# Linear attention on one Trainium2 core: a chunk of 128 tokens as one causal triangle in place of two of 64

## Chip, cores and metric

The kernel runs on one core of a Trainium2 chip. What is measured is the device time of one execution in microseconds (us); lower is better. The engines are named as in the profile: PE (TensorE matmuls), PEld (TensorE weight loads), DVE (VectorE), ACT (ScalarE), POOL (GpSimd), SP (SyncE).

## What is computed

The reference is a two-layer network on 2 sequences of 2048 tokens with 128 features. Only its first block, a causal linear attention with 16 heads of 8 features, is touched by the change. Cut to that:

```python
phi_q = elu(x @ Wq.T) + 1;  phi_k = elu(x @ Wk.T) + 1;  V = x @ Wv.T     # split into 16 heads of 8
mask = tril(ones(128, 128))
def step(carry, (q, k, v)):                          # one chunk of 128 tokens
    S, z = carry
    A = einsum('bhid,bhjd->bhij', q, k) * mask
    num = einsum('bhij,bhjd->bhid', A, v) + einsum('bhid,bhde->bhie', q, S)
    den = sum(A, -1) + einsum('bhid,bhd->bhi', q, z) + 1e-5
    return (S + k^T v, z + sum(k)), num / den
y = outs @ Wo.T + bo;   x = layernorm(x + y)
```

Behind it stand an int8 feed-forward layer whose scale is the largest |x| of all tokens, an LSTM-like recurrence and a mixture of experts, each with its layer norm.

## The kernel before

The program is written by hand for each engine; every order of instructions is a Python loop over one engine, and engines wait for each other by counting semaphores. The 4096 tokens are 8 tiles of 512, a tile is 4 chunks of 128, so there are 32 chunks, c = 0 to 31, with n = c mod 4. All of the attention comes first (about the first 184 us); the int8 layer can begin only when the largest |x| of all tokens is known, so nothing of the later layers covers a delay of the attention.

A chunk is handled in the kernel before as two halves of 64 queries. In a half h the two blocks of 32 keys on the diagonal are multiplied with the queries from that block to the end of the half: spans of 64 and 32 columns (`spans`, L359). The names and lines, in the order in which PE takes them for chunk c (L1809):

- `sums_turned(c-1)` (L1792) turns the previous chunk's sums `numT` by two transposes into bank 7, which the output projection shares; so it waits for `yattn_ready`, for DVE to have read the previous projection.
- `from_state(c)` (L1765) multiplies the queries with the carried state into `ps_numT`, two matmuls of 128 columns.
- `attend(c)` (L1776), once for each half: masked scores times the values, 8 matmuls each of 36 value columns (4 heads of 8 values and a one, which gives the denominator). It waits for `masked`.
- `from_first_half(c)` (L1771): for the second half's queries the first half's keys count whole, so their k-v sums (`kv_own[:, 0]`) are multiplied with those 64 queries, two matmuls of 64 columns.
- `attn_transposed(c-1)` (L1801), then for n = 0 `project_v`, for n = 3 `x_transposed`.
- `score(c+1)` (L1731): queries times keys, 16 matmuls of 32 rows into four PSUM banks, four at a time, one in each quarter of the array's rows.
- `out_project(c-1)` (L1805), then `key_values(c+1)` (L1747): the k-v sums of the first half (`k_first`, which has the second half's rows zero) and of the whole chunk (`k_tok`). Behind these come, for n = 0, 1 and 2, `project_q`, `project_k` and `k_transposed` of the next tile.

An f32 matmul of this program shows as two matmul instructions in the trace, so 16 matmuls are 32 instructions.

On DVE (L1235) a chunk is `normalise(c-1)` (`den`, `rden`, `attn`), for n = 1 `front_q` and for n = 2 `front_k` (`exp_k`, `kT`), `add_state(c)`, `mask(c+1)` (L1146), `residual` (L1187: `y_attn` and its statistics), `keep_values(c+1)` (L1153), and for n = 0 `attn_spread` and `largest` over an earlier tile. `mask` multiplies all scores of a chunk, in PSUM, by ones and zeros and writes them to SBUF. `residual` behind it writes `y_attn` and raises `yattn_ready`, for which PE's `sums_turned` waits. POOL sets buffers to zero at the start, splits keys by heads (`split_heads`, L886) and makes `xT_lo` (`x_low`, L850), for which the projections wait. The projections are each three fp32r matmuls of 512 columns.

Of the kernel before, what the change touches and what calls it, by code (L numbers as in the profile page):

```python
# [12 lines left out]
P = 128  # L13
# [9 lines left out]
def build_program(nc, x_in, Wq, Wk, Wv, Wo, bo, W8, w8_scale, ffn_bias, Wgates, gate_bias,  # L23
# [34 lines left out]
    with ExitStack() as ctx:  # L58
# [11 lines left out]
        HALF = CHUNK // 2  # L70
        SCORES = 2 * (HALF + 32)
        causal = sb("causal", [P, HALF])
        causal_half = sb("causal_half", [P, SCORES])
# [54 lines left out]
        k_first = [sb1(f"k_first{p}", [P, SUB, P]) for p in range(2)]  # L128
# [6 lines left out]
        kv_own = sb1("kv_own", [P, 2, QUADS, 64])  # L135
# [78 lines left out]
        ps_kv = pb[4][:, 0:2 * HEADS * DV].rearrange("p (h c) -> p h c", h=2)  # L214
# [31 lines left out]
        def ramp(recur, emit, begin, quantise=None, behind=lambda t, step: None, up_first=lambda: None):  # L246
# [69 lines left out]
            "q_ready k_ps expk_ready expk_min k_ready v_ps v_ready ktok_ps ktok_ready kfirst_zero kheads_p "  # L316
# [42 lines left out]
        def spans(h):  # L359

            return (2 * h, SCORES // 2 * h, HALF), (2 * h + 1, SCORES // 2 * h + HALF, 32)
# [102 lines left out]
        def _(act):  # L464
# [46 lines left out]
            def front_ktok(t, p):  # L511
                act.wait_ge(s["ktok_ps"], t + 1)
                if t > 1:
                    act.wait_ge(s["kv_ps"], SUB * (t - 1))
                else:
                    act.wait_ge(s["kfirst_zero"], p + 1)
                nc.scalar.activation(k_tok[p][:].rearrange("p s d -> p (s d)"), ps_proj[:], ACT.Copy)\
                  .then_inc(s["ktok_ready"], 1)
                nc.scalar.activation(k_first[p][0:HALF].rearrange("p s d -> p (s d)"), ps_proj[0:HALF, :], ACT.Copy)\
                  .then_inc(s["ktok_ready"], 1)  # L520

            def own_values(t, p, b):

                if b == 0:
                    act.wait_ge(s["v_ready"], t + 1)
                    if t > 1:
                        act.wait_ge(s["attn_num_ps"], 2 * SUB * (t - 1))
                    else:
                        act.wait_ge(s["vown_set"], 5 * (p + 1))
# [11 lines left out]
            def chunk_sums(c):  # L541
                act.wait_ge(s["state_used"], c + 1)
# [277 lines left out]
        def _(pool):  # L820
# [20 lines left out]
            for r in range(4):  # L841
                part = causal[32 * r:32 * r + 32, :]
                nc.gpsimd.affine_select(out=part, in_=part, compare_op=ALU.is_ge, fill=0.0, base=0,
                                        pattern=[[1, HALF]], channel_multiplier=-1).then_inc(s["span_set"], 1)
# [12 lines left out]
            def attention_zeros(p):  # L857
                nc.gpsimd.memset(k_first[p][:], 0.0).then_inc(s["kfirst_zero"], 1)
# [10 lines left out]
            nc.gpsimd.memset(k_first[0][:], 0.0).then_inc(s["kfirst_zero"], 1)  # L869
# [4 lines left out]
            nc.gpsimd.memset(kv_own[:], 0.0).then_inc(s["state_zero"], 1)  # L874
            pool.wait_ge(s["state_zero"], 4)
# [210 lines left out]
        def _(dve):  # L1086
# [16 lines left out]
            def parameters():  # L1103
                dve.wait_ge(s["wl_cols"], 16 * 6)
                nc.vector.tensor_scalar(gate_bh[:], gate_b[:, 0:3], 0.5, None, ALU.mult).then_inc(s["gate_bh_ready"], 1)
                dve.wait_ge(s["state_zero"], 5)
# [32 lines left out]
            def causal_spans():  # L1139
                dve.wait_ge(s["span_set"], 4)  # L1140
                for h in range(2):
                    for _, at, span in spans(h):
                        nc.vector.tensor_copy(causal_half[:, at:at + span], causal[:, 0:span]).then_inc(s["causal_set"], 1)
                dve.wait_ge(s["causal_set"], 4)

            def mask(c):  # L1146
                dve.wait_ge(s["score_ps"], c + 1)
                if c > 0:
                    dve.wait_ge(s["attn_num_ps"], 2 * c)
                nc.vector.tensor_tensor(scores[:], ps_scores, causal_half[:].unsqueeze(1).to_broadcast([P, QUADS, SCORES]),  # L1150
                                        ALU.mult).then_inc(s["masked"], 1)

            def keep_values(c):  # L1153

                dve.wait_ge(s["kv_ps"], c + 1)
                if c > 0:
                    dve.wait_ge(s["state_used"], c)
                    dve.wait_ge(s["state_ready"], c)
                for h in range(2):
                    nc.vector.tensor_tensor(kv_own[:, h, :, 0:QV].rearrange("p g (r d) -> p g r d", r=4),  # L1160
                                            ps_kv[:, h, :].rearrange("p (g r d) -> p g r d", g=QUADS, r=4), own_head,
                                            ALU.mult).then_inc(s["kv_own_ready"], 1)

            def add_state(c):
                dve.wait_ge(s["kv_own_ready"], 2 * c + 2)
                dve.wait_ge(s["state_used"], c)
                dve.wait_ge(s["state_ready"], c)
                nc.vector.tensor_tensor(state[:, (c + 1) % 2, :, 0:QV], state[:, state_slot(c), :, 0:QV],
                                        kv_own[:, 1, :, 0:QV], ALU.add).then_inc(s["state_ready"], 1)
# [65 lines left out]
            def attn_tile(t, p):  # L1235
                for n in range(SUB):
# [19 lines left out]
                    if more:  # L1256
                        keep_values(c + 1)
# [867 lines left out]
```

## Time and profile before

| | us |
|---|---|
| median of 3 runs (lowest, highest) | 537.06 (536.48, 537.79) |
| the profiled execution, its own time | 536.67 |
| its span, first to last instruction | 534.8 |
| PE busy, share of the span | 491.7, 92% |
| PEld | 395.7, 74% |
| DVE | 399.2, 75% |
| ACT | 323.0, 60% |
| POOL | 306.2, 57% |
| mean granted TensorE clock | 0.983 of 2.4 GHz |

The span is what the trace covers; the profiled execution's time is 1.9 us longer than its span. Busy shares are of the whole span, so they mix the attention with the later layers. A busy PE is a PE with some instruction in its pipe, not one at its peak. A row of the timeline gives the start, the length (merged over the instructions counted behind the x), the engine, line and operation, and in brackets how long the engine sat idle ahead of it and for whom.

### The profile page before, as it was taken

What the parts mean: (1) busy time and instruction counts of PE and PEld (TensorE: products, weight loads), DVE (VectorE), ACT (ScalarE), POOL (GpSimd) and SP (SyncE); (2) the same over time, 40 slices, a digit from 0 to 9 for tenths busy, and PEclk for the clock granted to TensorE, in tenths of its full rate; (3) what the DMA queues carried; (4) which work ended last, traced back from release to release, by engine and by line L of the source; (5) the groups of instructions that cost most, each with busy time, mean ns of one, the idle gap of its engine ahead of it and who ended that gap; (6) DMA issues with size and microseconds to landing.
All of it is one profiled execution on the core that took longest, in us unless ns stands there. A gap on an engine that the chain in (4) does not pass through costs nothing. (4 is left out here: it accounts for less than half of the span.)

```text
span 534.8 us, 12718 instructions
## 1 busy us (share of the span) xinstructions
PE 491.7 (92%) x4315; PEld 395.7 (74%) x4315; DVE 399.2 (75%) x1110; ACT 323.0 (60%) x710; POOL 306.2 (57%) x419
## 2 busy tenths in 40 slices
PE   7899999999999797799999899999999999999994
PEld 6788888888888574577777677777677777777783
DVE  4467587687686776786797897797887886888685
ACT  4555675675672235457757757757757757756553
POOL 6946264364374113376577676676676676657563
PEclk9999999999999679999999999999999999999998
DMA  5700000000000000000000000000000000000001
GB/s 136 178 23 19 5 22 9 17 21 3 4 3 2 0 2 1 2 0 0 2 2 1 20 1 2 20 2 0 20 2 2 20 0 2 21 1 1 21 0 40
DMA packets 15077, 8.36 MB, mean 16 GB/s; under 512 B 1603, under 2 KB 15014, under 8 KB 15014
## 3 DMA queue, kind: packets, MB, share of 16 engines
q1 hardware_dynamic: 15014, 7.56, 5.4%
q8 instruction: 34, 0.56, 0.4%
q14 instruction: 29, 0.24, 0.1%
HBM read 5.46 MB, written 2.10 MB: 14 GB/s over the span
## 5 line engine op out<-in xcount | busy, mean ns | idle before, releaser
L1041 POOL TENSOR_TENSOR hid_lo<-hid,hid_hi 128x512 fp32r<-128x512 f32 (+1 forms) x111 | 143.8, 1296 | 97.1 <-ACT hid_hi L732 93.9
L1546 DVE TENSOR_TENSOR gu<-bank0to,w_bc 128x512 f32<-128x512 f32 x88 | 60.7, 689 | 31.5 <-PE bank0to L1672 29.7
L1668 PE MATMUL bank0to<-x3T_hi,w_hi 128*128 128x512 f32 (+1 forms) x192 | 78.5, 409 | 0.0
L1672 PE MATMUL bank0to<-x3T_lo,w_hi 128*128 128x512 f32 (+1 forms) x192 | 75.9, 395 | 0.1
L1669 PE MATMUL bank0to<-x3T_hi,w_lo 128*128 128x512 f32 (+1 forms) x192 | 75.7, 394 | 0.0
L732 ACT ACTIVATE hid_hi<-hid 128x512 fp32r<-128x512 f32 (+1 forms) x112 | 69.9, 624 | 7.3 <-DVE hid L1554 6.0
L1150 DVE TENSOR_TENSOR scores<-bank0to,causal_half 128x768 f32<-128x768 f32 x32 | 30.6, 957 | 42.5 <-PE bank0to L1742 42.4
L1550 DVE TENSOR_TENSOR hid<-gu,bank0to 128x512 f32<-128x512 f32 x64 | 44.0, 688 | 20.5 <-ACT bank0to L721 18.8
L721 ACT ACTIVATE bank0to<-bank0to 128x512 f32<-128x512 f32 x64 | 37.6, 587 | 29.5 <-PE bank0to L1672 29.4
L1668 PE MATMUL bank<-hid_hi,w_hi 128*128 128x512 f32 (+1 forms) x112 | 44.8, 400 | 0.0
L1672 PE MATMUL bank<-hid_lo,w_hi 128*128 128x512 f32 (+1 forms) x112 | 44.4, 396 | 0.1
L1669 PE MATMUL bank<-hid_hi,w_lo 128*128 128x512 f32 (+1 forms) x112 | 44.3, 395 | 0.0
L1672 PEld LDWEIGHTS bank0to<-x3T_lo,w_hi 128*128 128x128 f32 (+1 forms) x192 | 35.8, 187 | 9.3 <-DVE x3T_lo L1476 0.5
L1669 PEld LDWEIGHTS bank0to<-x3T_hi,w_lo 128*128 128x128 f32 (+1 forms) x192 | 36.0, 187 | 7.4
L1668 PEld LDWEIGHTS bank0to<-x3T_hi,w_hi 128*128 128x128 f32 (+1 forms) x192 | 35.9, 187 | 7.5 <-ACT x3T_hi L700 0.2
L531 ACT ACTIVATE v_own<-v_tok 32x128 f32<-32x128 f32 x120 | 38.0, 317 | 2.8
L1742 PE MATMUL bank0to<-qT,k_heads 32*128 32x64 f32 (+1 forms) x1024 | 35.0, 273 | 0.3 <-POOL k_heads L892 0.3
L1742 PEld LDWEIGHTS bank0to<-qT,k_heads 32*128 32x128 f32 x1024 | 31.5, 186 | 4.6 <-issue 1.0
L1000 POOL TENSOR_TENSOR rstd<-var_eps,minus_half 128x4 f32<-128x4 f32 x27 | 29.3, 1085 | 4.3 <-POOL minus L997 0.4
L1786 PE MATMUL bank<-scores,v_own 128*36 128x64 f32 (+1 forms) x1024 | 30.0, 213 | 0.0
L1786 PEld LDWEIGHTS bank<-scores,v_own 128*36 128x36 f32 x1024 | 26.4, 117 | 4.7 <-issue 0.3
L900 POOL TENSOR_SCALAR a_var<-a_mv 128x4 f32<-128x4 f32 x7 | 1.4, 197 | 46.4 <-DVE a_mv L1204 46.4
(264 smaller groups left out, 1194.6 us busy)
## 6 DMA issues: line engine op xcount, KB each, us to landing
x_cur<-in_L_attn_x_dram SPq DMA_DIRECT2D x8, 256.0 KB, 2.8
out_dram<-x SPq DMA_DIRECT2D x7, 256.0 KB, 2.3
w_ff<-in_L_ffn_W_dram SPq DMA_DIRECT2D x2, 704.0 KB, 6.1
w_ff<-in_L_ffn_W_dram SPq DMA_DIRECT2D x8, 88.0 KB, 4.7
w_ff<-in_L_ffn_Ws_dram SPq DMA_DIRECT2D x2, 176.0 KB, 6.8
w_nat<-in_L_attn_W_dram SPq DMA_DIRECT2D x1, 256.0 KB, 3.4
out_dram<-x SPq DMA_DIRECT2D x2, 128.0 KB, 1.8
w_raw<-in_L_ffn_weight_int_dram SPq DMA_DIRECT2D x1, 128.0 KB, 4.2
```

The lines of the kernel that those rows point to most:

```text
L531: nc.scalar.activation(v_own[p][32 * r:32 * r + 32, :, QUADS * b:QUADS * (b + 1), r, 0:D], v_tok[p][32 * b:32 * b + 32, :, r::4, 0:D], ACT ...
L721: nc.scalar.activation(ps_g[j % 3][:], ps_g[j % 3][:], ACT.Silu).then_inc(s["silu_ready"], 1)
L732: nc.scalar.activation(hid_hi[b][0:m], hid[b][0:m], ACT.Copy).then_inc(s["hi_ready"], 1)
L1041: nc.gpsimd.tensor_tensor(hid_lo[b][0:m], hid[b][0:m], hid_hi[b][0:m].bitcast(F32), ALU.subtract)\
L1150: nc.vector.tensor_tensor(scores[:], ps_scores, causal_half[:].unsqueeze(1).to_broadcast([P, QUADS, SCORES]), ALU.mult).then_inc(s["masked ...
L1546: nc.vector.tensor_tensor(gu[j % 2][:], ps_u[j % 2][:], w_bc[p][:], ALU.mult)\
L1550: nc.vector.tensor_tensor(hid[b][:], gu[j % 2][:], ps_g[j % 3][:], ALU.mult)\
L1668: nc.tensor.matmul(o, w1, x_hi, start=first, stop=False)
L1669: nc.tensor.matmul(o, w0, x_hi, start=False, stop=False)
L1672: return nc.tensor.matmul(o, w1, x_lo, start=False, stop=last)
L1742: ins = nc.tensor.matmul(ps_scores[:, g, at:at + span], k_heads[p][rows, 4 * n + b, :, :].rearrange("p r j -> p (r j)"), qT[p][rows, end - ...
L1786: ins = nc.tensor.matmul(ps_numT[rows, end - size:end], v_own[p][:, n, QUADS * b + g, :, :].rearrange("p r d -> p (r d)"), scores[:, g, at ...
```

## The change

A chunk is one triangle. The four blocks of 32 keys are multiplied with the queries from that block to the end of the chunk, spans of 128, 96, 64 and 32 columns, 320 for each of the four groups of heads in place of 192. The k-v sums of the first half, the buffer `k_first`, its copy on ACT and its zeros on POOL, the two matmuls of `key_values` and the two of `from_first_half`, and one of the two products of `keep_values` fall away. `kv_own` has no gaps any more and needs no zeros, and the last chunk's k-v sums are no longer kept. In the last block of `attend` one matmul takes 64 value columns in place of 36, so that it closes the accumulation. The waits that counted two `attend` or two `kv_own` steps a chunk count one; `state_used` is raised by `from_state`, and ACT's copy of the sums waits for `attend`.

```diff
-        SCORES = 2 * (HALF + 32)
-        causal = sb("causal", [P, HALF])
+        SCORES = sum(CHUNK - 32 * b for b in range(4))
+        causal = sb("causal", [P, CHUNK])
...
-        k_first = [sb1(f"k_first{p}", [P, SUB, P]) for p in range(2)]
...
-        kv_own = sb1("kv_own", [P, 2, QUADS, 64])
+        kv_own = sb1("kv_own", [P, QUADS, QV])
...
-        def spans(h):
-
-            return (2 * h, SCORES // 2 * h, HALF), (2 * h + 1, SCORES // 2 * h + HALF, 32)
+        SPANS = []
+
+        for b in range(4):
+            SPANS.append((sum(size for _, size in SPANS), CHUNK - 32 * b))
...
-                nc.scalar.activation(k_first[p][0:HALF].rearrange("p s d -> p (s d)"), ps_proj[0:HALF, :], ACT.Copy)\
-                  .then_inc(s["ktok_ready"], 1)
...
             def attention_zeros(p):
-                nc.gpsimd.memset(k_first[p][:], 0.0).then_inc(s["kfirst_zero"], 1)
...
-            nc.gpsimd.memset(k_first[0][:], 0.0).then_inc(s["kfirst_zero"], 1)
...
-            nc.gpsimd.memset(kv_own[:], 0.0).then_inc(s["state_zero"], 1)
...
-                nc.vector.tensor_tensor(scores[:], ps_scores, causal_half[:].unsqueeze(1).to_broadcast([P, QUADS, SCORES]),
+                nc.vector.tensor_tensor(scores[:], ps_scores, causal_spans[:].unsqueeze(1).to_broadcast([P, QUADS, SCORES]),
                                         ALU.mult).then_inc(s["masked"], 1)
...
-                for h in range(2):
-                    nc.vector.tensor_tensor(kv_own[:, h, :, 0:QV].rearrange("p g (r d) -> p g r d", r=4),
-                                            ps_kv[:, h, :].rearrange("p (g r d) -> p g r d", g=QUADS, r=4), own_head,
-                                            ALU.mult).then_inc(s["kv_own_ready"], 1)
+                nc.vector.tensor_tensor(kv_own[:].rearrange("p g (r d) -> p g r d", r=4),
+                                        ps_kv.rearrange("p (g r d) -> p g r d", g=QUADS, r=4), own_head,
+                                        ALU.mult).then_inc(s["kv_own_ready"], 1)
...
-                    if more:
+                    if c + 2 < NC:
                         keep_values(c + 1)
...
+                end = CHUNK * (n + 1)
+                for b, (at, span) in enumerate(SPANS):
+                    for g in range(QUADS):
+                        rows = slice(32 * g, 32 * g + 32)
+                        ins = nc.tensor.matmul(ps_scores[:, g, at:at + span],
+                                               k_heads[p][rows, 4 * n + b, :, :].rearrange("p r j -> p (r j)"),
+                                               qT[p][rows, end - span:end], start=True, stop=True)
...
-            def from_first_half(c, n, p):
-
-                pe.wait_ge(s["kv_own_ready"], 2 * c + 2)
-                sums_times_q(kv_own[:, 0], n, p, HALF, False, True).then_inc(s["state_used"], 1)
...
+                for b, (at, size) in enumerate(SPANS):
...
                     for g in range(QUADS):
-                        rows = slice(64 * (g % 2), 64 * (g % 2) + QV)
-                        end = CHUNK * (g // 2) + HALF * (h + 1)
...
+                        closes = b == 3 and g > 1
+                        cols = 64 if closes and g == 2 else QV
+                        end = CHUNK * (g // 2 + 1)
```

The order of what remains is the same on every engine. On PE this is one chunk from `attend` to the output projection, before (matmuls as weight columns x moving columns):

```order
L1786 MATMUL bank<-scores,v_own 36x64 x4
L1786 MATMUL bank<-scores,v_own 36x32 x4
L1786 MATMUL bank<-scores,v_own 36x64 x4
L1786 MATMUL bank<-scores,v_own 36x32 x4
L1759 MATMUL bank<-qT,kv_own 100x64 x2
L1664 MATMUL bank<-ident,attn 128x128
L1742 MATMUL bank0to<-qT,k_heads 128x64 x4
L1742 MATMUL bank0to<-qT,k_heads 128x32 x4
L1742 MATMUL bank0to<-qT,k_heads 128x64 x4
L1742 MATMUL bank0to<-qT,k_heads 128x32 x4
L1807 MATMUL bank<-wT,attnT 128x128
```

and the same piece with the change, whose lines are shifted by up to 19:

```order
L1767 MATMUL bank<-scores,v_own 36x128 x4
L1767 MATMUL bank<-scores,v_own 36x96 x4
L1767 MATMUL bank<-scores,v_own 36x64 x4
L1767 MATMUL bank<-scores,v_own 36x32 x2
L1767 MATMUL bank<-scores,v_own 64x32
L1767 MATMUL bank<-scores,v_own 36x32
L1651 MATMUL bank<-ident,attn 128x128
L1728 MATMUL bank0to<-qT,k_heads 128x128 x4
L1728 MATMUL bank0to<-qT,k_heads 128x96 x4
L1728 MATMUL bank0to<-qT,k_heads 128x64 x4
L1728 MATMUL bank0to<-qT,k_heads 128x32 x4
L1789 MATMUL bank<-wT,attnT 128x128
```

Of these, `from_first_half` (`kv_own`) is gone, and `attend` (`v_own`) and `score` (`k_heads`) have as many matmuls with more columns.

On DVE, from `add_state` of a chunk to the normalising of it, before:

```order
L1168 TENSOR_TENSOR state<-state,kv_own 128x4x36
L1150 TENSOR_TENSOR scores<-bank0to,causal_half 128x768
L1193 TENSOR_TENSOR y_attn<-bank,x_bo 128x128
L1197 BN_STATS a_stats<-y_attn 128x6
L1160 TENSOR_TENSOR kv_own<-bank,head_of 128x4x36 x2
L1176 TENSOR_SCALAR den<-bank 128x16
```

and with the change, from the mask on:

```order
L1141 TENSOR_TENSOR scores<-bank0to,causal_spans 128x1280
L1180 TENSOR_TENSOR y_attn<-bank,x_bo 128x128
L1184 BN_STATS a_stats<-y_attn 128x6
L1148 TENSOR_TENSOR kv_own<-bank,head_of 128x144
L1163 TENSOR_SCALAR den<-bank 128x16
```

The mask has 1280 elements a partition in place of 768, and one product with `head_of` is left of two.

## Rows read from the trace of the kernel before

**Rows 1.** The page, busy time of each engine, share of the span, instructions.

```profile
PE 491.7 (92%) x4315; PEld 395.7 (74%) x4315; DVE 399.2 (75%) x1110; ACT 323.0 (60%) x710; POOL 306.2 (57%) x419
```

**Rows 2.** All instructions of the line of the mask: ns least/median/most, starts, shape.

```profile
L1150 DVE TENSOR_TENSOR scores<-bank0to,causal_half x32: 950/958/959, 16.1 to 173.5; 128x768 f32<-128x768 f32 x32
```

**Rows 3.** Waits from 20 to 185 us: us in total, times, longest.

```profile
PE bank L1664 <- DVE y_attn L1193: 6.6, 16, 1.1
```

**Rows 4.** Timeline of chunk 28 (no projections in it), PE and DVE.

```profile
156.52 0.92 PE L1786 MATMUL bank<-scores,v_own 128*36 128x64 f32 x32
...
157.37 0.56 PE L1759 MATMUL bank<-qT,kv_own 128*100 128x64 f32 x4
...
157.77 0.28 PE L1664 MATMUL bank<-ident,attn 128*128 128x128 f32 x1
...
157.97 1.09 PE L1742 MATMUL bank0to<-qT,k_heads 32*128 32x64 f32 x32
...
159.14 0.96 DVE L1150 TENSOR_TENSOR scores<-bank0to,causal_half 128x768 f32<-128x768 f32 x1 [1.70 <-PE bank0to L1742]
...
160.01 0.28 DVE L1193 TENSOR_TENSOR y_attn<-bank,x_bo 128x128 f32<-128x128 f32 x1
...
160.44 0.36 PE L1664 MATMUL bank<-ident,numT 100*128 100x100 f32 x2 [0.46 <-DVE y_attn L1193]
...
161.17 0.31 PE L1786 MATMUL bank<-scores,v_own 128*36 128x64 f32 x4
```

**Rows 5.** Timeline of chunk 13 (n = 1), the piece with late `attn`.

```profile
83.17 0.96 DVE L1150 TENSOR_TENSOR scores<-bank0to,causal_half 128x768 f32<-128x768 f32 x1 [2.74 <-PE bank0to L1742]
...
85.26 0.92 PE L1786 MATMUL bank<-scores,v_own 128*36 128x64 f32 x32
...
86.34 0.29 DVE L1183 TENSOR_TENSOR attn<-bank,rden 128x128 f32<-128x128 f32 x1
...
86.69 0.33 PE L1664 MATMUL bank<-ident,attn 128*128 128x128 f32 x1
...
86.94 1.09 PE L1742 MATMUL bank0to<-qT,k_heads 32*128 32x64 f32 x32
```

**Rows 6.** Timeline of chunk 14 (n = 2), where DVE comes late to the mask.

```profile
91.65 1.09 PE L1742 MATMUL bank0to<-qT,k_heads 32*128 32x64 f32 x32
...
92.99 0.95 DVE L1150 TENSOR_TENSOR scores<-bank0to,causal_half 128x768 f32<-128x768 f32 x1
```

**Rows 7.** DVE by line and shape: busy us, mean ns of one, idle before.

```profile
L1550 DVE TENSOR_TENSOR hid<-gu,bank0to 128x512 f32<-128x512 f32 x64 | 44.0, 688 | 20.5 <-ACT bank0to L721 18.8
...
L1160 DVE TENSOR_TENSOR kv_own<-bank,head_of 128x144 f32<-128x144 f32 x64 | 16.2, 295 | 0.3 <-PE bank L1753 0.3
```

**Rows 8.** Timeline of the weight loads of chunk 28.

```profile
157.97 0.98 PEld L1742 LDWEIGHTS bank0to<-qT,k_heads 32*128 32x128 f32 x32
159.00 0.30 PEld L1807 LDWEIGHTS bank<-wT,attnT 128*128 128x128 f32 x2
```

**Rows 9.** Timeline of the start, PE.

```profile
14.83 1.09 PE L1742 MATMUL bank0to<-qT,k_heads 32*128 32x64 f32 x32 [0.30 <-POOL k_heads L892]
...
22.94 0.47 PE L1668 MATMUL bank<-xT_hi,wT_hi 128*128 128x512 f32 x1 [0.75 <-POOL xT_lo L854]
```

**Rows 10.** Timeline of the start, POOL.

```profile
10.04 0.53 POOL L869 MEMSET k_first<- 128x512 f32 x1
...
12.07 0.74 POOL L874 MEMSET kv_own<- 128x512 f32 x1
...
17.80 0.52 POOL L858 MEMSET k_first<- 128x512 f32 x1
```

**Rows 11.** Busy us (instructions) of PE, PEld, DVE, ACT, POOL in a stretch, granted clock, DMA.

```profile
175.70:179.10 3.40, 3.40 (x43) 3.07 (x42) 3.16 (x13) 0.00 (x0) 0.77 (x1) 0.51 0.00 0
```

**Rows 12.** Timeline of PE at the last chunk.

```profile
175.58 0.42 PE L1664 MATMUL bank<-ident,numT 100*128 100x100 f32 x2 [1.12 <-DVE y_attn L1193]
...
178.26 0.93 PE L1759 MATMUL bank<-qT,kv_own 128*100 128x64 f32 x4
```

More of the change, by code:

```diff
@@ L1137, in first_heads, with mask_spans @@
                                             in_quad[:, r:r + 1], None, ALU.mult).then_inc(s["kheads_p"], 1)
[L1139 removed]
+            def mask_spans():
                 dve.wait_ge(s["span_set"], 4)
[L1141 to L1143 removed]
+                for at, span in SPANS:
+                    nc.vector.tensor_copy(causal_spans[:, at:at + span], causal[:, 0:span]).then_inc(s["causal_set"], 1)
                 dve.wait_ge(s["causal_set"], 4)
@@ L1736, in score @@
                 pe.wait_ge(s["masked"], c)
-                for h in range(2):
-                    end = CHUNK * n + HALF * (h + 1)
-                    for b, at, span in spans(h):
-                        for g in range(QUADS):
-                            rows = slice(32 * g, 32 * g + 32)
-                            ins = nc.tensor.matmul(ps_scores[:, g, at:at + span],
-                                                   k_heads[p][rows, 4 * n + b, :, :].rearrange("p r j -> p (r j)"),
-                                                   qT[p][rows, end - span:end], start=True, stop=True)
+                end = CHUNK * (n + 1)
[5 more added lines that the diff above has]
+                                               qT[p][rows, end - span:end], start=True, stop=True)
                 ins.then_inc(s["score_ps"], 1)
@@ L1748, in key_values @@
                 if n == 0:
-                    pe.wait_ge(s["ktok_ready"], 2 * (t + 1))
+                    pe.wait_ge(s["ktok_ready"], t + 1)
                     pe.wait_ge(s["v_ready"], t + 1)
-                pe.wait_ge(s["kv_own_ready"], 2 * c)
-                for h, keys in enumerate((k_first, k_tok)):
-                    ins = nc.tensor.matmul(ps_kv[:, h, :], keys[p][:, n, :],
-                                           v_tok[p][:, n, :, :].rearrange("p h d -> p (h d)"), start=True, stop=True)
-                ins.then_inc(s["kv_ps"], 1)
-            def sums_times_q(sums, n, p, at, first, last):
-                for pair in range(2):
-                    ins = nc.tensor.matmul(ps_numT[0:64 + QV, CHUNK * pair + at:CHUNK * (pair + 1)],
-                                           sums[:, 2 * pair:2 * pair + 2, :].rearrange("p g d -> p (g d)")[:, 0:64 + QV],
-                                           qT[p][:, CHUNK * n + at:CHUNK * (n + 1)], start=(first and pair == 0),
-                                           stop=(last and pair == 1))
-                return ins
+                pe.wait_ge(s["kv_own_ready"], c)
+                nc.tensor.matmul(ps_kv, k_tok[p][:, n, :], v_tok[p][:, n, :, :].rearrange("p h d -> p (h d)"),
+                                 start=True, stop=True).then_inc(s["kv_ps"], 1)
             def from_state(c, n, p):
@@ L1816, in attn_tile @@
                     from_state(c, n, p)
-                    attend(c, n, p, t, 0)
-                    attend(c, n, p, t, 1)
-                    from_first_half(c, n, p)
+                    attend(c, n, p, t)
                     if c > 0:
```

62 lines of the change are left out of this document (30 added, 32 removed).

## The prediction

> **What bounds the kernel now.** The busy times come first: PE 92% of the span, PEld 74%, DVE 75% [rows 1]. That looks like a kernel bound by PE, but it mixes stages. The 32 masks start between 16.1 and 173.5 us [rows 2], so the part that the change touches is 31 periods of 157.4 / 31 = 5.08 us, one a chunk. The list of waits is read next, for that part: PE stood still 16 times, 6.6 us together, ahead of the transposes of the sums, for `y_attn` [rows 3]. A PE that waits at the same place in chunk after chunk is not the bound there. The timeline of a chunk then shows the loop [rows 4]. `attend` starts at 156.52; `from_first_half` 0.85 later; `attn_transposed` 0.40 later; `score` 0.20 later; the mask 1.17 later; it lasts 0.96; and 1.07 after its end the next `attend` starts, at 161.17. That is 4.65 us, with no slack. In the last 1.07 lie `y_attn` (160.01 to 160.29), `sums_turned` at 160.44 after 0.46 of idle PE, and `from_state`. What PE does between `score` and `sums_turned` (the output projection, both products of `key_values`) is over before `y_attn` is; it costs nothing. So the loop is PE from `attend` to `score`, then DVE's mask and `y_attn`, then PE again.
>
> The chunks with projections are the same loop with more of PE between `attend` and `score` (n = 0, 3), and with two small delays. For n = 1 `attn` ends at 86.63, so that `score` starts 1.68 after `attend` (85.26 to 86.94) and not 1.45 [rows 4, 5]. For n = 2 DVE still has `kT` and the state to do, and the mask starts 0.25 after the end of the scores, not 0.08 [rows 4, 6].
>
> **The change part by part.** The sum is made against the profiled execution's 536.67 us, which lies 0.39 below the median of the runs, 537.06. A difference of 0.2%, 1.1 us, is about what a measurement of this kernel can tell from none.
>
> *Mask.* 512 elements take 688 ns, 768 take 958 [rows 2, 7], which is 1.05 ns for each further element; 512 more are +0.54 us. Nothing covers it. Masks 2 to 31 are 30 x 0.54 = +16.2. Masks 0 and 1 fall in the start, below.
>
> *`attend`.* As many matmuls, two at a time, but 80 columns in the mean in place of 48. 128 columns take 0.11 us: of the output projection's two weight loads of 0.19, merged 0.30 long, the second starts 0.11 after the first, behind 128 columns [rows 4, 8]. That is 0.86 ns a column. The 16 pairs of a chunk had 16 x 48 = 768 columns, 0.66 of the 0.85 seen; they get 1280, +0.44. If the pairs of 32 columns are paced by their 36 weight columns, it is 4 x (0.110 + 0.083 + 0.055 + 0.031) less 8 x (0.055 + 0.031), +0.43. I take 0.44, which leaves little for the one wide load.
>
> *`from_first_half`.* It leaves the loop with its 0.40 [rows 4]. The step from `attend`'s narrow matmuls to whole-array ones stays, now ahead of `attn_transposed`; and where that stands alone `score` follows 0.25 after it, not 0.20 [rows 4, 5]. PE's share is thus +0.44 - 0.40 + 0.05 = +0.09, times 30 = +2.7.
>
> *`score`.* Here the columns are free. The 32 loads are eight steps of four; they take 0.98, the last one 0.19, so a step is 0.79 / 7 = 0.113 [rows 8], the time of 128 weight columns, though half of the steps carry 64 columns (0.055) and half 32 (0.027). 128 columns need 0.110, still under the load. So 0; the upper bound, if the added columns show, is 2 x 128 columns = +0.22 a chunk. The page "TensorE: Matmul & The Clock Gate" of the Trainium skill (section "Part 3: Packing small matmuls — row/col tiling") says that a load overlaps with running matmuls only where its row group is another one. By that a wide block would wait for its own row group, and the upper bound would be the forecast. The output projection's second load runs under the first matmul of the same rows [rows 8], so I do not follow it.
>
> *`key_values`, `keep_values`, ACT's copy.* The first saves PE two instructions that lie inside its wait: 0. Where that cover is thin (n = 0 and 1, with a projection behind, the step from mask to `attend` is 1.13 [rows 5], not 1.07), the longer mask makes `y_attn` the last: -0.05 x 14 = -0.7. One product with `head_of` fewer saves DVE 0.29 at most, 0.22 in sequence. In the n = 1 chunks from 9 on, six, `attn` is no longer late: 1.68 becomes 1.45 + 0.09 = 1.54, which against the +0.09 already counted is -0.23 x 6 = -1.4. In the five n = 2 chunks from 10 to 26 DVE is no longer late: -0.17 x 5 = -0.9. ACT's copy of `k_first` is behind no one: 0.
>
> *Start.* POOL loses three fills: 0.53 and 0.74 ahead of the key split, for whose result the first scores waited 0.30, and 0.52 more ahead of `xT_lo`, for which PE waited 0.75 [rows 9, 10]. Without waits PE would reach that projection at 22.94 - 0.75 - 0.30, less two products of `key_values` at 0.25, plus 0.09: 21.5, and `xT_lo` is 1.8 us earlier, so not late. Gain 1.4. Both ends: 0.8 if POOL stays late, 2.4 if the first mask's chain shrinks too. At the end of the stage nothing is gained: `attend` and `from_first_half` change places in length.
>
> Sum: 16.2 + 2.7 - 0.7 - 1.4 - 0.9 - 1.4 = +14.5, so 536.7 + 14.5 = **551.2 us**; 2.7% above the profiled execution.
>
> **The rivals.** *A: the scores grow by their columns.* The waits of a quarter of the rows for itself add 0.22 x 31 = +6.8: 558.0. For it: no row shows 128 columns in such a step. Against it: the even 0.113 [rows 8].
>
> *B: the clock falls.* PE's wait ahead of `sums_turned` grows from 0.46 by the mask's 0.54 and the missing 0.25 of `key_values` to 1.25. Once now PE waits 1.12 there, at 175.58 [rows 12], and the granted clock of the stretch behind it is 0.51, the 1.2 GHz level [rows 11]; from `sums_turned` to the end of `attend` then takes 2.68 (175.58 to 178.26), where chunk 28 needs 160.44 to 161.17 and 0.85, 1.58. Each fall costs 1.1; one in every tile is +8.8: 560. Against it: `attend` keeps PE at work longer between the waits, and in the same place the stage now bears 0.46 without a fall.
>
> *C: PE is the bound after all, and the kernel gets faster.* If PE reached `sums_turned` later than `y_attn`, the mask would be free and PE's own sum would count: -0.40 + 0.05 + 0.44 - 0.25 = -0.16 a chunk, x 32 = -5.1, and -1.4 at the start: 530.2. It decides from the point where 0.54 of mask fits into PE's work behind `score`. The busy shares speak for it; the page "Perfetto Trace Analysis" of the Trainium skill (section "Identifying the Most-Contended Engine") says to relieve the engine with the highest occupancy first, which would be PE here. Against it: the idle 0.46 at that very place [rows 4], and 16 such waits [rows 3].
>
> *D: the change does little*, because a wait that I have not seen fills in. Then the time stays near 537; the order of the new program shows the 1280-element mask ahead of `y_attn`, so I give it almost nothing.
>
> **How the numbers follow.** Forecast 0.70, A 0.11, B 0.12, C 0.05, D 0.02. The range reaches from 547.0 (PE's share 0 in place of +2.7, the start a further 1 us better, a little to spare) to 558.0, A's time; it holds the forecast, A's lower half and a few falls of B, and leaves out C, D and the worst of B. Faster by over 0.2%: 0.05. Within 0.2%: 0.02. Slower: 0.93.
>
> **What would show it.** In the changed profile the mask should last 1.49 to 1.50 us, 32 times; `attend` to `attn_transposed` some 1.3 us and from there 0.25 to `score`; the loads of `score` 0.98 as now; PE idle ahead of `sums_turned` in nearly every chunk, 1.2 us in the last tile; and the masks from the first to the last spread over about 157.4 + 15 us. `score` at 1.2 would mean A, a granted clock under 1 between 20 and 185 us would mean B. If the mask were at 1.49 and the stage no longer, the loop above is not the one that binds, and the prediction is wrong at its root.

## The result and the profile after

The changed kernel took 551.43 us (median of 4 runs, 549.75 to 555.0) beside 536.77 (4 runs, 536.21 to 537.79): 1.0284 times the kernel before, 95% interval 1.026 to 1.0308. The profiled execution took 555.0, with a span of 553.0. A later measurement, on another chip, gave 554.99 (6 runs, 550.62 to 556.86) beside 537.33, 1.0346 [1.0316, 1.0377]. So the forecast of 551.2 met the first median and lies 3.8 under the second. All ten runs lie in the range, in the order of their mean clocks, as told below. A run more than 1.5% above the fastest of its own kernel counts as slow and stands outside every ratio; among the runs of this document that is one, of the sixth experiment.

The page of the changed kernel, its busy times:

```profile
PE 491.2 (89%) x4123; PEld 392.0 (71%) x4123; DVE 408.4 (74%) x1077; ACT 319.0 (58%) x702; POOL 304.1 (55%) x416
```

Against [rows 1] PE's busy time is the same, though 192 matmul instructions are gone and the span is 18 us longer. Nothing in this row tells that the kernel got slower. The mask's own line does (ns least/median/most, starts):

```profile
L1141 DVE TENSOR_TENSOR scores<-bank0to,causal_spans x32: 1491/1491/1493, 15.2 to 190.5; 128x1280 f32<-128x1280 f32 x32
```

The mask grew by 0.533, from 0.958 [rows 2], and the masks are spread over 175.3 us in place of 157.4: +17.9. The wait that answers to [rows 3], from 20 to 185 us (us in total, times, longest):

```profile
PE bank L1651 <- DVE y_attn L1180: 22.6, 28, 1.2
```

PE now waits in nearly every chunk. The timeline of chunk 27, which has no projections, answers to [rows 4] (the same place, called chunk 28 there after its mask):

```profile
171.38 1.36 PE L1767 MATMUL bank<-scores,v_own 128*36 128x128 f32 x32
...
172.68 0.33 PE L1651 MATMUL bank<-ident,attn 128*128 128x128 f32 x1
172.93 0.98 PEld L1728 LDWEIGHTS bank0to<-qT,k_heads 32*128 32x128 f32 x32
172.93 1.09 PE L1728 MATMUL bank0to<-qT,k_heads 32*128 32x128 f32 x32
...
174.09 1.49 DVE L1141 TENSOR_TENSOR scores<-bank0to,causal_spans 128x1280 f32<-128x1280 f32 x1 [1.49 <-PE bank0to L1728]
...
175.50 0.28 DVE L1180 TENSOR_TENSOR y_attn<-bank,x_bo 128x128 f32<-128x128 f32 x1
...
175.93 0.36 PE L1651 MATMUL bank<-ident,numT 100*128 100x100 f32 x2 [1.24 <-DVE y_attn L1180]
...
176.78 0.63 PE L1767 MATMUL bank<-scores,v_own 128*36 128x128 f32 x8
```

From `attend` to `attend` it is 5.40, with 1.20 from the mask's end to `attend`. The usual plain chunk, one without projections, has 5.28, with 1.07 there, as the chunk ahead of this one; where the 0.12 comes from is open. `attend` to the scores is 1.55 (before 1.45), the scores to the mask 1.16, and the scores themselves are what they were, 1.09 for the matmuls and 0.98 for the loads [rows 8], with blocks of 128 columns in them. Of chunks 21 and 22 (n = 1 and 2), the pieces that answer to [rows 5, 6]:

```profile
138.37 1.36 PE L1767 MATMUL bank<-scores,v_own 128*36 128x128 f32 x32
...
139.93 1.09 PE L1728 MATMUL bank0to<-qT,k_heads 32*128 32x128 f32 x32
...
143.65 1.36 PE L1767 MATMUL bank<-scores,v_own 128*36 128x128 f32 x32
...
145.20 1.09 PE L1728 MATMUL bank0to<-qT,k_heads 32*128 32x128 f32 x32
...
146.36 1.49 DVE L1141 TENSOR_TENSOR scores<-bank0to,causal_spans 128x1280 f32<-128x1280 f32 x1 [0.35 <-PE bank0to L1728]
```

From `attend` to `attend` 5.28 (138.37 to 143.65). With n = 1 the scores start 1.56 after `attend` (1.68 before): `attn` is in time. With n = 2 the mask starts 1.16 after the scores' start, as anywhere (1.34 before): DVE is in time.

Two chunks of this execution are longer than the others. Here is PE around 61 us, and then the granted clock of that stretch, of a second like it among the masks, and of two behind the attention (the busy times of PE, PEld, DVE, ACT, POOL, then the clock):

```profile
60.98 0.36 PE L1651 MATMUL bank<-ident,numT 100*128 100x100 f32 x2 [1.24 <-DVE y_attn L1180]
...
62.09 2.46 PE L1767 MATMUL bank<-scores,v_own 128*36 128x128 f32 x32
64.48 0.39 PE L1651 MATMUL bank<-ident,attn 128*128 128x128 f32 x1
```

```profile
61.20:64.70 3.50, 3.50 (x39) 3.08 (x38) 1.10 (x5) 0.33 (x2) 0.00 (x0) 0.51 0.00 0
85.10:88.50 3.40, 3.40 (x38) 3.04 (x37) 1.20 (x6) 0.34 (x1) 0.00 (x0) 0.51 0.02 5
221.00:224.60 3.60, 3.37 (x13) 2.48 (x13) 1.81 (x5) 3.06 (x8) 0.63 (x1) 0.59 0.00 0
245.00:248.50 3.50, 3.50 (x13) 2.63 (x11) 1.73 (x3) 1.77 (x4) 2.86 (x3) 0.58 0.00 0
```

PE waits 1.24 and then works at 0.51, the 1.2 GHz level. Such a stretch is called a fall below. From `sums_turned` to `attn_transposed` it takes 3.50 (60.98 to 64.48), and 3.61 in the second stretch, where a plain chunk needs 0.73 [rows 4] + 1.30 = 2.03. That is some 1.5 a fall, 3.0 for both, and 17.9 - 3.0 = 14.9 is left for the loop. The two falls behind the attention lie in work that the change does not touch.

### The profile page after: what moved, and what is told of

It is laid out like the page before. It is cut to its first block and busy times, and to the rows that moved or that the text cites. A ratio compares the mean times of both kernels' runs of the same rounds, so it can differ in the third digit from the quotient of the medians.

```text
span 553.0 us, 12280 instructions
## 1 busy us (share of the span) xinstructions
PE 491.2 (89%) x4123; PEld 392.0 (71%) x4123; DVE 408.4 (74%) x1077; ACT 319.0 (58%) x702; POOL 304.1 (55%) x416
## 5 line engine op out<-in xcount | busy, mean ns | idle before, releaser
L1141 DVE TENSOR_TENSOR scores<-bank0to,causal_spans 128x1280 f32<-128x1280 f32 x32 | 47.7, 1492 | 51.4 <-PE bank0to L1728 51.2
L1767 PE MATMUL bank<-scores,v_own 128*36 128x128 f32 (+4 forms) x1024 | 46.5, 246 | 0.0
L1767 PEld LDWEIGHTS bank<-scores,v_own 128*36 128x36 f32 (+1 forms) x1024 | 42.6, 120 | 5.0 <-issue 0.5
L539 ACT ACTIVATE numT<-bank 100x256 f32<-100x256 f32 x32 | 12.3, 383 | 49.3 <-PE bank L1767 49.3
L1728 PE MATMUL bank0to<-qT,k_heads 32*128 32x128 f32 (+3 forms) x1024 | 35.0, 273 | 0.1
L1651 PE MATMUL bank<-ident,numT 100*128 100x100 f32 x64 | 11.8, 267 | 25.8 <-DVE y_attn L1180 25.8
```

The source lines that it names most:

```text
L1141: nc.vector.tensor_tensor(scores[:], ps_scores, causal_spans[:].unsqueeze(1).to_broadcast([P, QUADS, SCORES]), ALU.mult).then_inc(s["maske ...
L1728: ins = nc.tensor.matmul(ps_scores[:, g, at:at + span], k_heads[p][rows, 4 * n + b, :, :].rearrange("p r j -> p (r j)"), qT[p][rows, end - ...
L1767: ins = nc.tensor.matmul(ps_numT[64 * (g % 2):64 * (g % 2) + cols, end - size:end], v_own[p][:, n, :, :, :].rearrange("p q r d -> p (q r d ...
```

## The experiments

Times are medians; the kernel before took 537.25 on the chip of the first four, 536.73 on that of the next four and 537.33 on that of the last four.

### Which part of the change costs

**The mask alone** (`e1_mask_768`). The changed kernel, with a mask of the first 192 columns in place of 320; the other scores stay zero, so a part of the attention is left out.

```diff
-                nc.vector.tensor_tensor(scores[:], ps_scores, causal_spans[:]...
+                nc.vector.tensor_tensor(scores[:, :, 0:192], ps_scores[:, :, 0:192], causal_spans[:, 0:192]...
```

> The changed kernel with the mask over the first 192 of the 320 columns of each group only, 768 elements a partition as before; the other scores are left at zero, so part of the attention is left out. Matmuls, their columns and their order are those of the changed kernel. The loop theory (mask, y_attn, sums_turned, from_state, attend, score in a ring without slack): the mask falls from 1.49 to 0.96 us and each of 30 periods with it, 30 x 0.53 = 16 us, so 535 us (533 to 537), and the ring of the last tile is 4.75 us in place of 5.28. Rival C (PE is the bound): within 1 us of 551. Rival A (the scores grew by their columns): about 544, as the other 7 us stay with the scores.

535.83 us, 0.998 [0.9962, 0.9998]. PE and DVE around chunk 26:

```profile
150.89 1.36 PE L1770 MATMUL bank<-scores,v_own 128*36 128x128 f32 x32
...
153.60 0.96 DVE L1143 TENSOR_TENSOR scores<-bank0to,causal_spans 128x768 f32<-128x768 f32 x1 [0.32 <-PE bank0to L1731]
...
154.90 0.36 PE L1654 MATMUL bank<-ident,numT 100*128 100x100 f32 x2 [0.27 <-DVE y_attn L1183]
...
155.63 1.36 PE L1770 MATMUL bank<-scores,v_own 128*36 128x128 f32 x32
```

PE does all the work of the triangle, and with the old mask's length the chunk is 4.74, 0.54 less than 5.28. The mask's length is the loss: 551.43 - 535.83 = 15.6. The long waits of PE go with it, and so may the falls that follow them, so the 15.6 is the loop and what hangs on it.

**`from_first_half` alone** (`e4_before_no_first_half`). The kernel before without it: the second half's queries get nothing from the first half's keys.

```diff
-                    from_first_half(c, n, p)
...
-                act.wait_ge(s["state_used"], c + 1)
+                act.wait_ge(s["attn_num_ps"], 2 * c + 2)
```

> The kernel before without from_first_half, so the first half's keys are left out of the second half's sums; key_values and keep_values stay. Loop theory: this PE work lies in the ring, so each period loses 0.40 less the 0.05 of the step into attn_transposed, save six chunks where attn is late anyway: 25 x 0.35 = -9, 528 us (526 to 530), with 1.05 to 1.10 us from attend to score in the last tile in place of 1.45. If the mask alone sets the pace: within 1 us of 537.

530.39 us, 0.9892 [0.9857, 0.9927]. Chunk 27, behind the projections' last n = 2 chunk:

```profile
147.62 1.09 PE L1742 MATMUL bank0to<-qT,k_heads 32*128 32x64 f32 x32
...
149.28 0.95 DVE L1150 TENSOR_TENSOR scores<-bank0to,causal_half 128x768 f32<-128x768 f32 x1
...
151.31 0.96 PE L1782 MATMUL bank<-scores,v_own 128*36 128x64 f32 x32
...
152.46 1.09 PE L1742 MATMUL bank0to<-qT,k_heads 32*128 32x64 f32 x32
...
155.65 0.55 PE L1782 MATMUL bank<-scores,v_own 128*36 128x64 f32 x15
```

`attend` to the scores is 1.15 in place of 1.45, and a plain chunk 4.34 (151.31 to 155.65): what leaves PE ahead of the scores is gained nearly in full, 0.31 of 0.35. The time fell short of the expected gain because DVE then comes late with n = 2: the mask starts 1.66 after the scores' start there (147.62 to 149.28), not 1.34. I had not counted that.

**The second product of `key_values` alone** (`e5_before_one_kv`). The kernel before with the whole chunk's sums only; the first half's keys are left out of the second half's sums.

```diff
-                for h, keys in enumerate((k_first, k_tok)):
+                for h, keys in ((1, k_tok),):
...
-                for h in range(2):
+                for h in (1,):
```

> The kernel before with the k-v sums of the whole chunk alone: one of the two matmuls of key_values and one of the two products of keep_values are gone, kv_own's first half stays zero, so the first half's keys are left out of the second half's sums. My theory (key_values lies inside PE's wait for y_attn, the loop goes over the mask): a chunk without projections keeps 4.65, PE waits about 0.25 longer ahead of the turning of the sums; what is gained comes from DVE in the n = 1 and n = 2 chunks (-0.23 x 6, -0.17 x 5), from n = 0 and 1 (-0.05 x 14) and one product at the start, together about -3.5: 533.5 (532.5 to 535.5). Rival (key_values is on the path that sets the period): 0.25 x 31 = 7.7 less, 529.5, and the plain chunk at 4.40. From the fourth experiment, where the n = 2 chunks were late on DVE, I also look whether these are late here: with one product less they should not be.

534.63 us, 0.9964 [0.9949, 0.9979], inside the range that was expected. Around the mask of chunk 28:

```profile
157.14 0.96 DVE L1150 TENSOR_TENSOR scores<-bank0to,causal_half 128x768 f32<-128x768 f32 x1 [1.22 <-PE bank0to L1742]
...
158.44 0.36 PE L1664 MATMUL bank<-ident,numT 100*128 100x100 f32 x2 [0.70 <-DVE y_attn L1193]
```

The 0.25 that PE saves became wait, 0.70 in place of 0.46 [rows 4], and the next `attend` follows the mask as before. In a plain chunk this matmul was worth nothing on PE. What was gained, 2.1, must come from the other chunks, as expected from DVE above all, but not in full: in some n = 2 chunks the mask is still late, so part of that small term was misjudged.

**The fills at the start** (`e6_after_fills`). The changed kernel with three POOL fills put back.

```diff
+                nc.gpsimd.memset(spare[0][:], 0.0).then_inc(s["spare_zero"], 1)
```

> The changed kernel with three POOL fills of 128x512 put back where the fills of k_first and kv_own had stood, into spare buffers. My theory (the gain at the start comes from POOL's shorter queue ahead of the key split and of xT_lo): the first scores go from 13.90 back to about 14.8, xT_lo from 20.09 back to about 21.9, the second attend from 22.98 back to about 24.3; the time goes up by 1.4, 552.8 beside 551.4, and the chunks behind the start stay at 5.28. Rival (the start shrank for PE's or DVE's own shorter work): attend at 22.98 as now, 551.4. The times of the changed kernel differ by more than 1.4 from run to run, so the starts in the trace decide.

558.22 us (the median of five, 553.01 to 560.16, three of them at 558 or above; a sixth took 563.66), 1.038 [1.0339, 1.0422]: far above what was expected, though its profiled execution took 553.01. PE at the start of the first profile of the changed kernel, of a second one (`e12_after_again`, below), and of this kernel:

```profile
13.90 1.09 PE L1728 MATMUL bank0to<-qT,k_heads 32*128 32x128 f32 x32
...
21.51 0.47 PE L1655 MATMUL bank<-xT_hi,wT_hi 128*128 128x512 f32 x1 [0.65 <-POOL xT_lo L849]
```

```profile
14.64 1.09 PE L1728 MATMUL bank0to<-qT,k_heads 32*128 32x128 f32 x32
...
22.28 0.47 PE L1655 MATMUL bank<-xT_hi,wT_hi 128*128 128x512 f32 x1 [0.68 <-POOL xT_lo L849]
```

```profile
15.11 1.09 PE L1733 MATMUL bank0to<-qT,k_heads 32*128 32x128 f32 x32 [0.29 <-POOL k_heads L889]
...
23.20 0.47 PE L1660 MATMUL bank<-xT_hi,wT_hi 128*128 128x512 f32 x1 [1.12 <-POOL xT_lo L850]
```

With the fills the wait of [rows 9] for the keys is back, 0.29, and the one for `xT_lo` is 0.45 longer. So the fills are worth 0.74, not 1.4; POOL is late for `xT_lo` with or without them. The rest of the earlier start in the first profile was not there in the second: the first scores moved from 13.90 to 14.64 with no wait shown. Why most runs took 558 and not 552.8 is the question of the next group.

### The clock

**Filler in PE's waits** (`e7_after_filler`): the changed kernel with matmuls of the identity ahead of `key_values`, into columns that nobody reads.

```diff
+                for _ in range((4, 1, 1, 2)[n] if c > 1 else 0):
+                    nc.tensor.matmul(pb[4][:, 256:256 + P], ident[:], ident[:], start=True, stop=True)
```

> The changed kernel with matmuls of the identity with itself, 128 columns each, ahead of key_values, into columns of a bank that nobody reads: 4 for a chunk of n = 0, 1 for n = 1 and 2, 2 for n = 3. They stand in PE's wait for y_attn. Theory (the two stretches at 0.51 in the attention follow PE's long waits, and cost about 1.55 each): no stretch at 0.51 between 20 and 185, every plain chunk still 5.28, no n = 0 to n = 1 pair longer than 5.72 + 6.17; in the median of the changed kernel there is about one such fall, so 549.5 to 550.5, and the runs closer together than 549.75 to 555.0. Rival 1 (the falls have nothing to do with PE's waits): they are still there in the attention, 551.4. Rival 2 (the added matmuls are on the path): the plain chunk grows by 0.22 or more, 555 or above.

550.13 us (548.41 to 554.23), 1.0267 [1.0235, 1.0299]. The profile showed no fall between 20 and 185, and plain chunks of 5.28; but two of six runs still were at 552.95 and 554.23 with mean clocks of 0.982 and 0.979, and the runs lie no closer together than without the filler, so this alone decides nothing. It left PE waits of 10.0 us in all, 1.45 in the last chunk.

**Filler that leaves no wait, in the kernel with the fills** (`e11_after_fills_filler`), whose runs had the lowest mean clocks, down to 0.959:

```diff
+                for _ in range(((5, 5, 3, 5) if t == NT - 1 else (5, 2, 2, 3))[n] if c > 1 else 0):
+                    nc.tensor.matmul(pb[4][:, 256:256 + P], ident[:], ident[:], start=True, stop=True)
```

> The sixth experiment (the changed kernel with the three fills back) with matmuls of the identity in PE's waits, 5, 2, 2 and 3 for n = 0 to 3, and 5, 5, 3, 5 in the last tile. The sixth had runs from 553.0 at a mean clock of 0.984 to 563.7 at 0.959. If the falls in the attention follow PE's waits of 1.2 for y_attn, they go: all runs at 0.980 or more, median 553 (552 to 555), no stretch at 0.51 between 20 and 185. If they have another cause, the runs spread as before, median 557 or above. If the filler is on the path, the plain chunk is over 5.30.

**The changed kernel again** (`e12_after_again`), on the same chip:

> The changed kernel itself once more, beside the kernel before on the same chip, to tell how far its time moves with the clock: 551.4 (549.5 to 555), in the order of the mean clock of each run; the start as in the first profile, the second attend at 22.98; the two stretches at 0.51 in the attention, if they depend on the execution, are elsewhere or not there at all. If they come from the program alone, they are again at 61.2 and 85.1.

With the filler 550.57 us (550.2 to 552.52, mean clocks 0.984 to 0.993), 1.0274 [1.0253, 1.0295], which is below the range expected; without it 554.99 (550.62 to 556.86, clocks 0.968 to 0.987). More work on PE made it 4.4 us faster, though this kernel has the three fills to carry. The stretch from 20 to 190 us of the profile with filler, and of that without:

```profile
20.00:190.00 170.00, 166.27 (x2648) 146.16 (x2648) 118.17 (x304) 87.33 (x241) 77.74 (x130) 1.00 0.05 13
```

```profile
20.00:190.00 170.00, 144.70 (x2433) 124.20 (x2431) 120.54 (x305) 87.03 (x240) 76.64 (x128) 1.00 0.05 13
```

PE is busy for 166.27 of 170 us in the one and 144.70 in the other, at the same plain chunk of 5.28: the filler is hidden in the wait. Both profiled executions had the full clock in this stretch; the one without filler is its fastest run, 550.62, the others 551.68 to 556.86. The two falls of the first profile are thus not of the program alone: they come in some executions. That they depend on PE's waits is borne out by the runs: on this chip five of five with filler took 552.52 or less, four of six without it 554.84 or more; and the kernel with the fills, which had taken 558 or above in three of five runs on the chip before, had none such with the filler. It is not shown for each run, as only the profiled ones tell where the clock fell. In the first profile two falls lie behind the attention, where no filler stands, and the time behind the last mask is 2.3 longer there than in the second profile. In which executions a wait is followed by a fall stays open.

The second profile of the changed kernel has no falls among its masks, and so gives the loop by itself:

```profile
L1141 DVE TENSOR_TENSOR scores<-bank0to,causal_spans x32: 1490/1492/1492, 15.9 to 188.4; 128x1280 f32<-128x1280 f32 x32
```

A spread of 172.5, 15.1 more than before; the prediction had named some 15. PE at the last chunk of this profile, which answers to [rows 12]:

```profile
191.06 0.36 PE L1651 MATMUL bank<-ident,numT 100*128 100x100 f32 x2 [1.90 <-DVE y_attn L1180]
...
193.47 0.48 PE L1651 MATMUL bank<-ident,attn 128*128 128x128 f32 x1
```

Here too the clock falls behind the wait, but later: from 191.0 to 192.0 the granted clock is 1.00, from 192.6 to 194.0 it is 0.50. From `sums_turned` to `attn_transposed` it takes 2.41, where the kernel before, which falls at once [rows 11], took 3.41 (175.58 to 178.99).

### Out of the loop

**`y_attn` ahead of the mask** takes the mask's length out of the way to `sums_turned`. In the changed kernel (`e2_after_y_first`) and in the one before (`e3_before_y_first`), on DVE:

```diff
+                    if c > 0:
+                        residual(*last)
+                    if more:
                         mask(c + 1)
...
-                        residual(t, p, n - 1)
+                        residual_stats(*last)
```

> The changed kernel with DVE writing y_attn ahead of the mask and not behind it; all the work is done. Loop theory: PE's sums_turned and from_state then run under the mask. In the last tile the mask would start 1.77 us after the scores (behind the output projection and y_attn) and not 1.17, but the next attend follows its end by 0.10 and not 1.07: 3.36 against 3.74, -0.38 in 30 periods, 540 us (537 to 543). Rival: PE waits for the mask itself and y_attn only happens to lie behind it; then the mask's later start is paid in full, 30 x 0.6 = +18, 569 us. Rival C: no change, 551.

> The kernel before with y_attn ahead of the mask; all the work is done. Loop theory: -0.37 us a period where PE has room, which with both products of key_values and a projection behind the scores (n = 0 and 1) it has not: 16 periods x 0.37 = -6, 531 us (528 to 534). If PE were the bound of the kernel before, no change: 537. If the mask's later start is paid, 555.

544.0 us, 1.0146 [1.0121, 1.017], and 533.95, 0.9957 [0.9938, 0.9976]. Chunk 27 of the first:

```profile
157.40 1.09 PE L1734 MATMUL bank0to<-qT,k_heads 32*128 32x128 f32 x32
...
158.95 0.29 DVE L1180 TENSOR_TENSOR y_attn<-bank,x_bo 128x128 f32<-128x128 f32 x1 [0.19 <-PE bank L1795]
159.16 1.48 DVE L1141 TENSOR_TENSOR scores<-bank0to,causal_spans 128x1280 f32<-128x1280 f32 x1
...
160.69 0.53 PE L1773 MATMUL bank<-scores,v_own 128*36 128x128 f32 x6 [0.48 <-DVE scores L1141]
```

`attend` starts 0.05 behind the mask, not 1.07, the mask 1.76 behind the scores' start, not 1.16; the plain chunk is 4.84. The first was expected at 537 to 543 and missed that range; the second lies inside its own, near the upper end. In both `attn_spread` and `largest` of the n = 0 chunk (`amax` is the latter's) now end later, and with n = 1 `attn` is late again. In the first:

```profile
86.80 0.65 DVE L1221 TENSOR_REDUCE amax<-x_all 128x1 f32<-128x512 f32 x1
...
88.20 0.33 PE L1657 MATMUL bank<-ident,attn 128*128 128x128 f32 x1 [0.60 <-DVE attn L1170]
```

**These two moved** to where DVE waits for scores, and POOL's `split_weights` to the end of its tile, in the kernel before (`e9_before_y_first_spread_later`):

```diff
+                    if n == 1 and t > 0:
+                        attn_spread(t - 1)
+                    if n == 1 and t > 1:
+                        largest(t - 2)
                     if c > 0:
                         residual(*last)
```

> The kernel before with y_attn ahead of the mask (the third experiment), attn_spread and largest moved ahead of the mask of the n = 1 chunk, and POOL's split of weights (split_weights) moved to the end of its tile, so that the later attn_spread doesn't hold up the key split. From the third experiment's 533.95: attn of the n = 1 chunks is no longer late, 1.95 between attend and scores becomes 1.46, -0.49 x 6 = -2.9: 531.0 (529.5 to 533). Rival (POOL's queue comes late to the key split or to xT_lo): PE waits for k_heads or xT_lo in every tile, 535 or above.

530.33 us (529.55 to 533.75), 0.9902 [0.9874, 0.993]. PE in a chunk of n = 1:

```profile
141.49 0.92 PE L1792 MATMUL bank<-scores,v_own 128*36 128x64 f32 x32
...
142.95 1.09 PE L1748 MATMUL bank0to<-qT,k_heads 32*128 32x64 f32 x32
```

The scores are again 1.46 behind `attend`. Of the versions that do all the work this is the fastest, 1% below the kernel before.

**The mask in two parts, in the changed kernel**, with `y_attn` first and the two moved (`e8_after_y_first_two_masks`), and then with `split_weights` moved too (`e10_after_y_first_two_masks_pool`):

```diff
+                for cols in (slice(0, CHUNK), slice(CHUNK, SCORES)):
...
+                    if b < 2:
+                        pe.wait_ge(s["masked"], 2 * c + 1 + b)
```

> The changed kernel with three edits on DVE: y_attn ahead of the mask (as in the second experiment), attn_spread and largest of earlier tiles moved from behind the mask of the n = 0 chunk to ahead of that of the n = 1 chunk, where DVE waits for scores, and the mask in two instructions, the first of the 128 columns of the first key block (512 elements, 0.69 by the row of that length), the second of the other 192 (768, 0.96); attend begins behind the first. From the second experiment's 544.0: the n = 1 chunks lose their late attn, 0.67 x 7 = -4.7; in a plain chunk attend starts 0.06 after the first part, its first block takes 0.44, then it waits for the second part, which ends 0.96 after the first: the other blocks start at 0.69 + 0.96 + 0.06 in place of 1.48 + 0.06 + 0.44, -0.27 a chunk, x 30 = -8.1. 531.2 (529 to 534), plain chunk 4.57. Rival (PE becomes the bound in the chunks with projections, or the two instructions cost more): -0.27 only in n = 2 and 3, 535.

> The eighth experiment (y_attn first, mask in two parts) with POOL's split_weights moved to the end of its tile. In the eighth, scores of a new tile waited 0.69 for k_heads, which POOL split late because its chain now starts at the later attn_spread; attend to score was 3.17 in n = 3 and 2.90 in n = 0, where the second experiment had 1.99 and 2.44. With POOL's queue shorter both go back: -(1.18 + 0.46) x 7 = -11.5, 541.0 to 529.5 (528 to 532). Rival (the key split is late for DVE's kT, not for POOL's queue): 538 or above, and POOL idle ahead of k_heads.

541.01 us, 1.0087 [1.0072, 1.0103], and 536.68, 1.0004 [0.9984, 1.0023]; both missed. In the eighth POOL split the keys late for a new tile. In the tenth that wait is gone, but it was 4.6 us in all, not the 11.5 that had been expected from it. PE in the eighth, then PE and DVE in a plain chunk of the tenth:

```profile
98.43 1.09 PE L1736 MATMUL bank0to<-qT,k_heads 32*128 32x128 f32 x32 [0.69 <-POOL k_heads L884]
```

```profile
157.59 1.09 PE L1736 MATMUL bank0to<-qT,k_heads 32*128 32x128 f32 x32
...
159.35 1.54 DVE L1142 TENSOR_TENSOR scores<-bank0to,causal_spans 128x512 f32<-128x512 f32 x2
...
160.31 1.56 PE L1776 MATMUL bank<-scores,v_own 128*36 128x128 f32 x32
...
160.94 0.81 PEld L1776 LDWEIGHTS bank<-scores,v_own 128*36 128x36 f32 x24 [0.27 <-DVE scores L1142]
...
162.05 0.33 PE L1659 MATMUL bank<-ident,attn 128*128 128x128 f32 x1 [0.18 <-DVE attn L1172]
162.31 1.09 PE L1736 MATMUL bank0to<-qT,k_heads 32*128 32x128 f32 x32
```

`attend` starts 0.58 before the mask ends (160.31; 159.35 + 1.54 = 160.89), but the scores follow 2.00 later, not 1.55. PE's loads stand still 0.27 inside `attend`, for the second part of the mask, and then PE waits 0.18 for `attn`, which stands behind that part on DVE and is now the last. The plain chunk is 4.72 (157.59 to 162.31), 0.12 less than with one mask. New waits took the place of the old one.

## Why the prediction was right, and where it was not

- **The loop.** It held: the mask at 1.49, one chunk longer by the mask's growth plus PE's share (5.28 - 4.65 = 0.63; predicted 0.54 + 0.09), spread 15.1 more without falls. The first experiment takes the mask alone back to its old length and gets the time back.
- **PE's share, +2.7.** Held: 1.55 for 1.45 from `attend` to the scores, 30 x 0.10 = 3.0. `from_first_half` alone measured 0.31 of a plain chunk, as its 0.40 less the step of 0.05 had it within 0.04.
- **`score`, 0.** Held, and rival A fell: 1.09 and 0.98 with the wide blocks. The trace does not agree with the sentence that the prediction took from the Trainium skill (page "TensorE: Matmul & The Clock Gate", section "Part 3: Packing small matmuls — row/col tiling"). Another sentence of that section lets a load run ahead of running matmuls also where it goes to the background weight buffer, and with that one the rows are in keeping.
- **`key_values` and `keep_values`.** 0 on PE held (the fifth experiment: 0.24 more wait, no shorter plain chunk). `attn` with n = 1 and DVE with n = 2 are in time, as the terms of -1.4 and -0.9 had it.
- **Start, -1.4.** Mis-sized. The fills are worth 0.74, and POOL stays late for `xT_lo`, 0.65 and 0.68; that is near the lower end given, 0.8. The first profile seemed to show the 1.4, because its first scores came earlier still, for which no wait is shown; the second profile didn't.
- **The end of the stage, 0.** Missed, the other way. Against the kernel before, the second profile starts mask 2 0.6 earlier (26.47, 27.03); from there to the end of the last mask it takes 16.0 more (the prediction's terms for the loop add up to 15.9); and behind the last mask it takes 1.7 less. Of that 1.0 is the fall of the last chunk, which in the kernel before lies wholly on the sums and `attend` and here comes later; the other 0.7 is not traced. So the start gave 0.8 less than forecast and the end 1.7 that had been put at nothing; the two errors partly cancel.
- **No fall of the clock.** This step failed in part. Rival B, at 0.12, was taken as a case apart; it is a cost that comes in some executions of this kernel: the ten runs lie between 549.75 and 556.86 in the order of their mean clocks, 0.987 to 0.968. The price of one was too low, 1.1 for some 1.5. The profiled execution without a fall among the masks took 550.62, which is 13.9 above the sum's base of 536.67; the forecast of +14.5 was a little high for it. The clock brings the median up to the forecast on one chip and 3.8 over it on the other, so that the first median met it within 0.2 was luck; that the loss is the mask's was not.
- **Rival C fell** at its own place: PE waits 1.24 there. The busy share does not tell the bound here: with filler PE is busy for 166.27 of 170 us, without it for 144.70, and the plain chunk is the same. The Trainium skill (page "Perfetto Trace Analysis", section "Identifying the Most-Contended Engine") says itself that for TensorE the matmuls' busy share is no good measure of how near the limit it is, and asks for the loads' share among others; that is 74% beside 75% for DVE [rows 1], so by it PE does not stand out as the prediction had it.

## What to carry to other kernels

In this kernel, saving matmuls paid only where PE's work is on the loop: of the three removed a chunk (each shows as two instructions) one lay in a wait and gave a plain chunk nothing, two lay ahead of the scores and gave 0.31, and the 512 elements added to one DVE instruction cost 0.53 a chunk. Ahead of such a change follow one period from the chain's start back to itself and ask of each instruction whether it lies inside a wait. Then look at what stands behind the longest instruction on its own engine for no reason but order: taking `y_attn` out from behind the mask, and moving the two that then came late together with POOL's `split_weights`, gave 7.0 us (537.33 to 530.33) with the old triangles.

## What had not been expected of the hardware

Work that nobody needs made a kernel faster: filler in PE's waits, of up to 1.9, took the kernel with the fills from 558.22 to 550.57 (the kernel before stood at 536.73 and 537.33 on the two chips), and the runs from 7 us apart to 2. On one chip it stood 4.4 below the changed kernel without filler. One fall to 1.2 GHz cost some 1.5 from the turning of the sums to the end of `attend`, where PE has no slack.
